# Step 0 multiplied as plain float32 from unsplit tiles, the first two tiles of W split last, steps 1 to 3 reordered

## What was changed

W's first two tiles are no longer split at the start: step 0 multiplies `quan` by the unsplit tiles as plain float32, 8 matmuls in place of 24, and the tiles are split last, just ahead of step 4. Steps 8 and 12 join `FOLDED`. In steps 1 to 3 DVE dequantises earlier among the counts of the next step, PE starts a step's high-by-high products ahead of the next low-rank product, ACT places `high_weff` ahead of the norms and masks that followed it, and `take_m` goes ahead of step 6's, 10's and 14's masks. There are 15 filling matmuls where there were 18.

```diff
-        SPLITS = [B0[0], A0[0], B0[1], B0[2], W[0], W[1], A0[1], A1, W[2], W[3], W[4], W[5], W[6], W[7]]
-        BY_POOL = [B0[1], B0[2], W[0], W[1], A0[1], W[2], W[3], A1, W[4], W[5], W[6], W[7]]
+        SPLITS = [B0[0], A0[0], B0[1], B0[2], A0[1], W[2], W[3], W[4], A1, W[5], W[6], W[7], W[0], W[1]]
+        BY_POOL = [B0[1], B0[2], A0[1], W[2], W[3], A1, W[4], W[5], W[6], W[7], W[0], W[1]]
-        FOLDED = (7, 9, 10, 11, 13, 14, 15)
+        FOLDED = tuple(range(7, STEPS))
 # POOL
-            low(W[0])
-            low(W[1])
             weigh(2)
             normalise(2)
             diag(2)
             diag(3)
+            low(A0[1])
+            low(W[2])
+            normalise(3)
+            low(W[3])
             low_weff(0)
-            low(A0[1])
-            normalise(3)
...
             low_weff(3)
+            low(W[0])
+            low(W[1])
 # ACT
-            masks(0, range(1, 4))
-            high(W[0])
-            masks(0, range(4, NM))
+            masks(0, range(1, NM))
             copy_delta(2)
             masks(1, range(0, 2))
-            high(W[1])
+            high(A0[1])
             masks(1, range(2, 4))
+            high(W[2])
             high_weff(0, 0)
             high_weff(0, 1)
             masks(1, range(4, NM))
             copy_delta(3)
-            for piece in (A0[1], A1, W[2]):
-                high(piece)
+            high(W[3])
             masks(2, range(NM))
...
+            masks(5, range(0, 2))
+            high(W[0])
             copy_delta(7)
+            high(W[1])
+            masks(5, range(2, NM))
 # DVE
+            for k in (1, 2, 3):
+                if k == 1:
+                    count(k, 5)
                     weigh(3)
+                else:
+                    weigh(k + 2)
+                    count(k, 5)
+                count(k, 6)
+                count(k + 1, 0)
+                minus_norm(k)
+                count(k + 1, 1)
+                plus_norm(k)
+                dequantise(k, 0)
+                dequantise(k, 1)
+                count(k + 1, 2)
+                dequantise(k, 2)
+                count(k + 1, 3)
+                dequantise(k, 3)
+                count(k + 1, 4)
 # PE
-            for n in range(18):
+            for n in range(15):
                 t_.matmul(acc[3][:, 0:QC], a0_hi[:, 0:P], a0_hi[:, 0:QC], start=True, stop=True)
-            accumulate_by_parts(0)
+            for t in range(OP):
+                weff_wait(pe, 0, t)
+                pe.wait_ge(diag_added, t + 1)
+                for i, h in [(i, h) for i in range(QI) for h in range(2)]:
+                    last = t_.matmul(acc[2 * i + h][:], quan[:, 0, block_of(t, i)],
+                                     stage[:, slot(W[t]), h * HB:(h + 1) * HB], start=t == 0, stop=False)
+            last.then_inc(whole_mm, 1)
             high_wait(pe, A0[1])
             low_wait(pe, A0[1])
             delta_product(4)
+            high_by_high(1)
+            high_by_low(1, 0)
             delta_product(5)
-            accumulate_by_parts(1)
-            for k in range(3):
-                if k == 2:
-                    accumulate_by_parts(2)
-                accumulate_u(k)
+            high_by_low(1, 1)
+            low_by_high(1)
+            high_by_high(2)
+            accumulate_u(0)
+            accumulate_u(1)
+            delta_product(6)
+            high_by_low(2, 0)
+            high_by_low(2, 1)
+            low_by_high(2)
+            accumulate_u(2)
+            delta_product(7)
+            high_by_high(3)
+            high_by_low(3, 0)
+            high_by_low(3, 1)
             delta_product(8)
-            accumulate_by_parts(3)
+            low_by_high(3)
             accumulate_u(3)
 # PE, add_high
+                if k == NJ:
+                    high_wait(pe, W[t])
+                    low_wait(pe, W[t])
```

More of the change, by code:

```diff
@@ L190, in two_layers @@
         weff_used = sem("weff_used")
+        whole_mm = sem("whole_mm")
         m_acc = sem("m_acc")
@@ L597, in _ @@
             diag(3)
+            low(A0[1])
+            low(W[2])
+            normalise(3)
+            low(W[3])
             low_weff(0)
-            low(A0[1])
-            normalise(3)
             diag(4)
             diag(5)
-            low(W[2])
-            low(W[3])
             low_weff(1)
             low(A1)
+            low(W[4])
+            low(W[5])
             diag(6)
             diag(7)
-            low(W[4])
-            low(W[5])
             low_weff(2)
@@ L696, in take_m @@
                 act.wait_ge(m_acc, 4 * q + bank + 1)
+                if q == 0:
+                    low_wait(act, W[1])
                 half = ((b11_raw, b12_raw) if q < 2 else (b21_raw, b22_raw))[bank % 2]
@@ L751, in _ @@
             copy_delta(4)
-            high(W[3])
             high_weff(1, 1)
-            copy_delta(5)
             high(W[4])
             masks(3, range(0, 3))
+            high(A1)
             high(W[5])
+            copy_delta(5)
             masks(3, range(3, NM))
-            copy_delta(6)
+            high_weff(2, 0)
+            high(W[6])
+            high_weff(2, 1)
             normalise(4)
             masks(4, range(0, 2))
-            high_weff(2, 0)
-            high_weff(2, 1)
+            copy_delta(6)
             masks(4, range(2, NM))
-            for piece in (W[6], W[7]):
-                high(piece)
-            copy_delta(7)
[L768 to L772, removed]
+            high_weff(3, 0)
+            high(W[7])
+            high_weff(3, 1)
+            normalise(5)
+            masks(5, range(0, 2))
+            high(W[0])
+            copy_delta(7)
+            high(W[1])
+            masks(5, range(2, NM))
             copy_delta(8)
@@ L779, in _ @@
                 oldest = m // NJ - 2 if m >= 8 and m % NJ == 0 and m < 18 else None
-                if ended == 2:
+                high_weff(m - 2, 0)
+                if ended is not None:
                     for bank in range(4):
                         take_m(ended, bank)
-                high_weff(m - 2, 0)
                 if m >= 7 and m + 2 < STEPS:
@@ L793, in _ @@
                 else:
[L794 to L802, removed]
+                    masks(m, range(0, 3))
                     high_weff(m - 2, 1)
@@ L1052, in dequantise @@
                         weff_lo_wait(dve, k - 3)
+                    if k == 3:
+                        dve.wait_ge(whole_mm, 1)
                     if k in DIAGONAL:
@@ L1071, in _ @@
                 dequantise(0, n)
-            for n in range(2, 7):
+            for n in range(2, 5):
                 count(1, n)
-                if n == 5:
+            for k in (1, 2, 3):
+                if k == 1:
+                    count(k, 5)
                     weigh(3)
-            WEIGH_AT = {2: 3, 3: 0, 4: 0}
-            for i in range(2, STEPS + 1):
+                else:
[13 more added lines that the diff above has]
+                count(k + 1, 4)
+            weigh(6)
+            for n in range(5, 7):
+                count(4, n)
+            for i in range(5, STEPS + 1):
                 count(i, 0)
@@ L1097, in _ @@
                     for n in range(4):
-                        if WEIGH_AT.get(i) == n:
-                            weigh(i + 2)
                         count(i, n + 2)
@@ L1410, in accumulate, with high_by_high @@
                     accumulate_u(k)
-            def accumulate_by_parts(k):
-                banks = [(i, h) for i in range(QI) for h in range(2)]
+            def high_by_high(k):
                 for t in range(OP):
@@ L1417, in accumulate_by_parts, with high_by_low, low_by_high @@
                     high_wait(pe, W[k * OP + t])
-                    for i, h in banks:
+                    for i, h in [(i, h) for i in range(QI) for h in range(2)]:
                         t_.matmul(acc[2 * i + h][:], weff_hi[:, k % 3, t, i * P:(i + 1) * P],
[L1420 to L1427, removed]
+                                  w_hi[:, k * OP + t, h * HB:(h + 1) * HB], start=False, stop=False)
+            def high_by_low(k, t):
+                low_wait(pe, W[k * OP + t])
+                for i, h in [(i, h) for i in range(QI) for h in range(2)]:
+                    t_.matmul(acc[2 * i + h][:], weff_hi[:, k % 3, t, i * P:(i + 1) * P],
+                              w_lo[:, k * OP + t, h * HB:(h + 1) * HB], start=False, stop=False)
+            def low_by_high(k):
                 weff_lo_wait(pe, k)
-                for i, h in banks:
+                for i, h in [(i, h) for i in range(QI) for h in range(2)]:
                     add_low(k, i, h)
```

## What the kernel has to compute

```python
# layer 0: quantised weight with a low-rank part; cb is the codebook over its largest magnitude
lora_delta = lora_B @ lora_A * 0.5                         # (1024, 64) @ (64, 1024)
scale = exp(scale_log)                                     # one per row and group of 128 columns
normalized = ((weight + lora_delta).reshape(O, I // 128, 128)) / scale
idx = searchsorted((cb[:-1] + cb[1:]) * 0.5, normalized, side='left')
w = (cb[idx] - normalized) + normalized
w_eff = (w * scale).reshape(O, I) + lora_delta
x = x + x @ w_eff.T                                        # x is (8, 256, 1024)
# layer 1: W (1024, 1024) and one of 16 adapters of rank 16 for each of the 8 sequences
x = x + (x @ W + (x @ A[adapter]) @ B[adapter])
```

## Where the time went without the edit

| | before |
|---|---|
| time, median of 3 runs | 315.58 us (315.46 to 316.1) |
| the profiled execution's own time | 315.45 us |
| its span | 313.6 us |
| mean granted clock of PE | 0.995 |
| busy: PE, DVE, ACT, POOL | 293.8, 252.5, 176.1, 112.1 us |
| granted clock, in tenths, in the first eight of 40 slices | 9 9 9 9 7 9 9 9 |
| 96 additions of a mask (L1028, DVE, 128x512) | 71.7 us, 747 ns each |
| 96 masks (L682, ACT, 128x512) | 62.9 us, 718 ns each |
| 8 low parts of W's tiles (L513, POOL, 128x1024) | 19.0 us, 2390 ns each |

### Its profile

One profiled execution on the slowest core, in us unless ns is written; L12 is line 12 of the kernel. 1 busy time (PEld: TensorE's weight loads), 2 busy tenths in 40 slices (PEclk: granted clock), 3 DMA queues, 4 the chain that ended last, 5 costly groups with the idle time before them and its releaser, 6 DMA issues.

```text
span 313.6 us, 4611 instructions
## 1 busy us (share of the span) xinstructions
PE 293.8 (94%) x1415; PEld 247.0 (79%) x1415; DVE 252.5 (81%) x421; ACT 176.1 (56%) x297; POOL 112.1 (36%) x103
## 2 busy tenths in 40 slices
PE   1395989999999999999999999999999999999996
PEld 1294878788888778888888888888888888888885
DVE  6899999999999999999996956928838649559341
ACT  3898999999899798586143413413505323234100
POOL 0899989799699957332000000000000000000000
PEclk9999799999999999999999999999999999999999
DMA  6964210111114000053028091370560640821202
GB/s 189 364 209 179 70 34 13 57 34 33 33 37 167 1 2 0 0 153 117 0 76 262 1 306 29 88 247 0 141 193 0 200 134 0 289 45 51 85 33 101
DMA packets 13476, 31.17 MB, mean 99 GB/s; under 512 B 2323, under 2 KB 7955, under 8 KB 12435
## 3 DMA queue, kind: packets, MB, share of 16 engines
q1 hardware_dynamic: 13458, 30.98, 31.6%
HBM read 22.58 MB, written 8.39 MB: 99 GB/s over the span
## 4 chain that ended last, share of the span: by engine, by line
PE 64%; DVE 15%; POOL 8%; issue 6%; ACT 5%; DMA 1%; DVEq 0%; SPq 0%; POOLq 0%; ACTq 0%
PE acc L1501 11%; PE acc L1500 11%; PE acc L1499 11%; DVE q_ps L1028 9%; PE q_ps L1499 5%; PE q_ps L1500 5%; PE q_ps L1501 5%; PE ps_u L1486 5%; PE acc L1380 5%; ACT mask L682 3%; PE acc L1388 2%; PE acc L1505 2%; POOL weff_lo L557 2%; POOL norm L530 2%; DVE q_ps L1023 1%
## 5 line engine op out<-in xcount | busy, mean ns | idle before, releaser
L1028 DVE SCALAR_TENSOR_TENSOR q_ps<-mask,dcb,q_ps 128x512 f32<-128x512 uint8 x96 | 71.7, 747 | 2.4 <-ACT mask L682 0.8
L682 ACT ACTIVATE mask<-norm,negbrk 128x512 uint8<-128x512 f32 x96 | 62.9, 718 | 1.2 <-DVE norm L1001 1.1
L1380 PE MATMUL acc<-w_hi,weff_hi 128*128 128x512 f32 x96 | 38.1, 397 | 1.0 <-ACT b_raw L698 0.6
L1380 PE MATMUL acc<-w_lo,weff_hi 128*128 128x512 f32 x96 | 37.5, 391 | 0.0
L1388 PE MATMUL acc<-w_hi,weff_lo 128*128 128x512 f32 x128 | 32.1, 393 | 0.0
L863 ACT ACTIVATE p_hl<-ps_u 128x256 fp32r<-128x256 f32 x8 | 3.1, 382 | 44.2 <-PE ps_u L1486 44.2
L557 POOL TENSOR_TENSOR weff_lo<-quan,weff_hi 128x256 fp32r<-128x256 f32 x32 | 24.1, 770 | 9.8 <-ACT weff_hi L691 9.6
L829 ACT ACTIVATE s_hi<-s_whole 128x1024 fp32r<-128x1024 f32 x8 | 8.5, 1064 | 32.8 <-DVE s_whole L1145 32.8
L1388 PEld LDWEIGHTS acc<-w_hi,weff_lo 128*128 128x128 f32 x128 | 23.2, 188 | 4.7 <-POOL weff_lo L557 0.4
L1499 PE MATMUL acc<-t_hi,s_hi 128*128 128x512 f32 x64 | 24.9, 389 | 0.0
L1500 PE MATMUL acc<-t_lo,s_hi 128*128 128x512 f32 x64 | 24.9, 389 | 0.0
(11 more groups left out here) (181 smaller groups left out, 819.2 us busy)
## 6 DMA issues: line engine op xcount, KB each, us to landing
x_raw<-xT SPq DMA_DIRECT2D x8, 1024.0 KB, 5.8
y_out<-y SPq DMA_DIRECT2D x14, 512.0 KB, 2.9
stage<-w SPq DMA_DIRECT2D x8, 512.0 KB, 6.0
b_raw<-lora_b SPq DMA_DIRECT2D x64, 64.0 KB, 3.7
wraw<-weight SPq DMA_DIRECT2D x14, 256.0 KB, 3.0
y_out<-y SPq DMA_DIRECT2D x3, 256.0 KB, 2.0
stage<-weight SPq DMA_DIRECT2D x2, 256.0 KB, 6.1
stage<-lora_a SPq DMA_DIRECT2D x8, 64.0 KB, 2.9
```

The costliest lines, as they stand in the source:

```text
L682: a.activation(mask[:, k % 2, i, :], norm[:, k % NN, :], ACT.Sign, bias=negbrk[:, i + 1:i + 2]).then_inc(mask_ready, 1)
L1028: v.scalar_tensor_tensor(out=bank, in0=mask[:, k % 2, n - 1, :], scalar=dcb[:, n:n + 1], in1=bank, op0=ALU.mult, op1=ALU.add).then_inc(sel ...
L1380: t_.matmul(acc[2 * i + h][:], weff_hi[:, k % 3, t, i * P:(i + 1) * P], w[:, j * OP + t, h * HB:(h + 1) * HB], start=j == 0 and n == 0 and ...
```

## On the chip

The kernel now needs 2.8% more time.

| | before | changed |
|---|---|---|
| time, median of 4 runs | 315.84 us (315.46 to 316.35) | 324.85 us (324.26 to 325.35) |
| span of the profiled execution | 313.6 us | 323.5 us |
| mean granted clock of PE | 0.995 | 0.979 |
| busy: PE, DVE, ACT, POOL | 293.8, 252.5, 176.1, 112.1 us | 297.5, 252.8, 176.9, 114.4 us |

The change makes the kernel slower: the ratio is 1.0284, with a 95% interval of 1.0264 to 1.0304. The forecast was 313.9 us, faster. The profiled execution is the slowest of the four (325.35 us). The busiest engine, PE, is busy for 3.7 us more, so most of the 9 us is in waits.

A forecast was written before the change was run, and what follows sets the result against it. The prediction took PE and DVE together to bound the 16 steps. From 315.6 us it took 2.2 for DVE being earlier at step 12 and added 0.5 for POOL's folds: 313.9 us, range 311.8 to 316.6.

The forecast's parts named there:

- PE could be 2 to 3 us ahead at step 4: On PE at the start of step 4: the early reordering, net of the float32 cost, was to gain 2 to 3 us.
- DVE's sums lead the chain until 107.84: Chain of the kernel before: DVE's sums were taken to lead until 107.84 us, PE to carry it from 109.33 us.
- Step 1's products would no longer stand behind the low-rank product: On PE in step 1: first products were to be freed from the low-rank product that idled PE for 3.23 us.
- The hope that the low clock of that stretch would go: On PE around step 1's low-rank product: the slice with a granted clock of 0.7 might go.
- The float32 step: On PE at step 0: eight plain float32 matmuls, four passes each assumed, 7.2 us against 5.4, 1.8 us more.
- DVE was to be 2.2 us earlier: On DVE at step 12: 0.7 us from step 0's masks, 1.5 us from folding steps 8 and 12.
- POOL pays 1.29 us for each of two folds: On POOL at steps 8 and 12: 1.29 us per new fold, with 0.4 us free of 20; charged 0.5 us.
- the strongest way to a slower kernel: POOL becomes slowest before step 4, holding norms and low parts back: early gain lost, 1 us added, 316.6 us; slower's chance 0.25.

## Looking back

### Why the prediction was wrong

The forecast was 313.9 us, in a range from 311.8 to 316.6, and the kernel took 324.85. **The main cause of the 9.0 us is the order of two engines' queues between 30 and 50 us.** ACT's split of W's tile 6 was placed ahead of step 2's second high part and of step 4's norm, while POOL adds tile 6's diagonal (the identity, which a tile of W must have before it is split) only behind three low parts, of which the first waited for a late split of the adapters. ACT stood idle for 4.03 us, PE for 4.20 and DVE for 3.70, and PE then worked at the lower of its two clocks (a granted clock of 0.5, 1.2 GHz) until the slice from 48 us. With nothing but the two diagonals of POOL moved ahead of those low parts the kernel took 318.74 us, 6.1 us less. With the low-rank product of step 6 put ahead of twelve small products on PE as well it took 318.35 us; this is called the kernel with both moves below.

- **The step that failed: "PE could be 2 to 3 us ahead at step 4".** It was 7.2 us late (62.68 us against 55.49). The forecast summed what each engine gains and loses as work (315.6 - 2.2 for DVE + 0.5 for POOL), and the sum had no term for waits that the new order makes. It never followed what each queue holds in front of the instruction that is waited for. The lines of the change showed all that was needed: the diagonals of tiles 6 and 7, which stood behind one low part, had moved behind three, and the split of tile 6 had moved ahead of a high part. The two low parts put in front of them are enough for the wait: the adapters' low part ended at 36.04 us, so a diagonal of 0.46 us right behind it would have been done by 36.5, ahead of ACT, which was ready for tile 6 at 37.15 us (an estimate from the timelines of the changed kernel; this order was not run). That ScalarE and GpSimd take their instructions strictly in order is also in the Trainium skill, "PSUM — Partial Sum Buffer", in the section "Engine vs sequencer instructions"; the trace agrees, as ACT stood 4.03 us in front of one split with later work ready: the norm of step 4, whose sum DVE had made at 30 us, started 1.3 us after the split.
- **The forecast had two engines, DVE and PE, bound the 16 steps, with "DVE's sums lead the chain until 107.84": misread.** In the chain of the kernel before, all the work from 44.86 to 77.13 us is POOL's (rows below). The change puts two more low parts, of 2.39 us each, ahead of step 7's sum and a fold into step 8, on the engine that already led there.
- **Step 1's products would no longer stand behind the low-rank product for which PE waited: right.** Its first products started at 28.05 us instead of 31.01, its last at 33.24 instead of 36.75. The hope that the low clock of that stretch would go was met in the profiled execution, in part by luck: with POOL's two diagonals moved ahead the clock fell there again (0.83 between 30 and 40 us), though PE's order was the same, and why is open. Overall it was wrong, as the half clock came from 40 to 48 us, behind a longer idle time of PE.
- **The float32 step was to cost 7.2 us instead of 5.4, 1.8 us more: too high, and without effect.** With that step alone in the old kernel it took 6.46 us against 6.32, and the kernel 315.73 us against 315.86, no difference. So the 24 matmuls cost more in their place than 24 times the 0.226 us of a steady run. The 7.2 us forecast had four passes at 0.226 us each; the 6.46 us are 0.81 us for a matmul. The Trainium skill, "FP8 and Floating Point Precision", in TensorE Precision Notes, states four passes for true float32. The trace shows two records for each matmul and can't show the passes, and by the price above four whole ones of 0.226 us were not paid.
- **DVE was to be 2.2 us earlier, 0.7 us of it from step 0's masks and 1.5 from the folds: the first part was not there.** With the split of W out of these masks, DVE's pass behind the last of the counts started at 16.02 us, against 15.95 before. Only 0.2 us was gained on the way, from DVE's second count (11.80 us against 11.56) to this pass. In the kernel with both moves DVE begins step 4's counts at 39.95 us, the same time as in the old kernel. The two passes that the folds spare take 0.69 us each and not 0.76, so 1.4 us, and they sit behind POOL.
- **POOL pays 1.29 us for each of two folds, of which the forecast charged 0.5 us: the sign was right, the size too small.** Taking the two folds out again saved 0.7 us in the changed kernel, barely clear of the scatter, and 1.2 us in the kernel with both moves (318.35 to 317.18 us), and that is net of DVE's two passes of 0.69 us. So the two folds, which the forecast made a gain of 1.0 us (1.5 less 0.5), lose time here.
- **As the strongest way to a slower kernel the forecast named POOL's backlog ahead of step 4, with 1 us on top.** The backlog was there: with both moves POOL still began step 7's sum at 54.73 us instead of 51.83. With the splits of the adapters and of W's first tiles taken forward it began at 52.16 us, and the kernel took 317.13 us, 1.2 us less. But what cost 6 us was not POOL's load, it was one wait for POOL in the middle of ACT's queue, and the lower clock behind it.

The rows of that chain in the kernel before (start, length, piece):

```profile
43.83 0.96 ACT w_hi L656
44.86 2.87 POOL w_lo L513 x2
...
76.43 0.70 POOL weff_lo L557
...
77.54 0.75 DVE q_ps L1028
```

So of the 9.0 us, 6.1 go with POOL's two diagonals and 0.4 more with the low-rank product. Of the 2.5 us that are left, 1.2 go with the backlog and 1.2 with the folds (0.8 and 0.9 by the ratios to the kernel before timed beside each), each removed without the other; whether the two add up was not tried. If they did, the kernel would be near 316.0 us, an estimate (318.35 - 1.2 - 1.2), which is about the time before; by the ratios it would be 316.4 us. Why the new order would then be no faster than the old is open. That the copies of the banks now stand ahead of step 6's, 10's and 14's masks may have a part in it (PE waits 1.14 us at step 4 for them with both moves), but their old place was not tried. Nor were DVE's earlier dequantising and the 15 filling matmuls in place of 18.

### What to carry to other kernels

Where engines feed one another through in-order queues, a reordering is judged by following each moved instruction to what it waits for, and by what stands behind it in its own queue; sums of busy time can't show a wait. When a producer's small operation (here 0.46 us) stands behind large ones (here 7 us), it is issued as soon as its input is there. Work that is put off to a later stage lands in front of what that stage needs, and is only free if the engine has a gap there; here taking such work forward again gave back 1.2 us.

### What the runs showed of the hardware

Eight plain float32 matmuls of 128x128 by 512 columns took 6.46 and 6.57 us, 0.81 to 0.82 us each, where three rounded ones take 3 x 0.226 = 0.68 us. In the kernel before, the 24 rounded ones of this step took 6.32 us in their place (20.27 to 26.59 us). One plain matmul in place of three was thus nearly free on PE. The granted clock fell in the same slice of 2 us in which PE went idle (38.4 us), and came back only in the slice from 48 us, though PE had work again from 42.6 us. What lets it fall is not settled by these runs: after waits of PE of 1.13 and 0.64 us it was full from 30 to 38 us in the changed kernel, and after waits of 0.89 and 0.63 us, with the same order on PE and POOL's two diagonals moved ahead, it was 0.83 from 30 to 40 us.
